# Gated attention and feed-forward block: scores over a stepped mask, three x1 buffers, small steps moved between engines, new orders and banks

### What is the reference?

```python
def block(x, ctx, g_x, g_f):
    q = layernorm(x) @ Wq.T
    k, v = split(ctx @ Wkv_expand.T)
    p = softmax(where(causal, q @ k.T / sqrt(32), min))     # per head
    x = x + tanh(g_x) * ((p @ v) @ Wout.T)
    qx, sx, s = quantize(layernorm(x)[:, up_index])         # fp8 grid, scale per row
    g, u = qlinear(qx, w_gate), qlinear(qx, w_up)           # 512 -> 1408
    qt, st, s = quantize((silu(g) * u)[:, down_index])
    return x + tanh(g_f) * qlinear(qt, w_down)              # 1408 -> 512
```

### What does the change do?

The score tile of a pair of heads is laid out so that the causal mask is added to columns 0 to 127 and 256 to 383 of each bank, and the second query tile meets all 256 keys in one product in place of two. `x1` has three buffers. The split of the maxima goes from VectorE to GpSimd, with its sign moved into constant rows of -1 that a DMA writes beside the keys. The negative mean of the second norm is no longer a step: the factor goes into ScalarE's scale, and its consequences into later constants. The row scale `sx` goes from VectorE's gate step into ScalarE's silu. The row scale `st` is made on ScalarE. The mean of the first norm comes from ScalarE's accumulation with a scale. The PSUM bank tables and the order of the steps on all five engines are new; the loop begins at -8.

```diff
     NF = TT * CF
     RING = 6
+    NX = 3
...
+        minus_ones = sb("minus_ones", [3 * TT * NH, P], BF16)
...
-        x1 = [sb(f"x1_{i}", [P, TT, H]) for i in range(2)]
-        sum2 = sb("sum2", [P, TT])
+        x1 = [sb(f"x1_{i}", [P, TT, H]) for i in range(NX)]
+        sum2 = sb("sum2", [P, NX, TT])
...
-        score_pair = (pairs[2], pairs[1], pairs[0], pairs[2], pairs[0], pairs[1], pairs[0], pairs[1])
-        shifted_pair = (pairs[3], pairs[0], pairs[2], pairs[3], pairs[2], pairs[0], pairs[3], pairs[0])
-        turn_bank = bank[3]
-        weighted_bank = (bank[3], bank[6])
-        sum_bank = bank[4]
+        score_pair = (pairs[2], pairs[1], pairs[0], pairs[1], pairs[0], pairs[1], pairs[0], pairs[1])
+        shifted_pair = (pairs[3], pairs[2], pairs[3], pairs[2], pairs[3], pairs[0], pairs[2], pairs[3])
+        turn_bank = bank[6]
+        weighted_bank = (bank[2], bank[0])
+        sum_bank = bank[3]
...
+            def keys_ones(i):
+                sp.wait_ge(const, N_CONST_FIRST)
+                sp.dma_start(K4[i][96:99, :, :].rearrange("r h (t s) -> r (h t) s", t=TT), minus_ones[:, :]).then_inc(k_ones[i], 16)
...
+            def max_parts(b):      # GpSimd
+                pool.wait_ge(max_done, 8 * b + 8)
+                m = mx[:, :, :].rearrange("p h t -> p (h t)")
+                chained(pool.tensor_copy(m_parts[:, 0, :], m))
+                chained(pool.tensor_tensor(m_rest[:, :], m, m_parts[:, 0, :], ALU.subtract))
+                chained(pool.tensor_copy(m_parts[:, 1, :], m_rest[:, :]))
+                pool.tensor_tensor(m_parts[:, 2, :], m_rest[:, :], m_parts[:, 1, :], ALU.subtract).then_inc(parts_done, 1)
...
                 for h in range(2):
-                    pe.matmul(w[:, h * 512:h * 512 + 2 * P], identb[:, :], causal2[:, :, :].rearrange("p a k -> p (a k)"),
-                              start=True, stop=False, skip_group_check=True)
+                    diagonal = w[:, h * 512:h * 512 + 512].rearrange("p (a k) -> p a k", a=2)[:, :, 0:P]
+                    pe.matmul(diagonal, identb[:, :], causal2[:, :, :], start=True, stop=False, skip_group_check=True)
...
-                    pe.matmul(w[:, tok(4 * h)], q0, k0, start=False, stop=True, skip_group_check=True)
-                    pe.matmul(w[:, tok(4 * h + 1)], q1, k1, start=False, stop=True, skip_group_check=True)
-                    last = pe.matmul(w[:, tok(4 * h + 2)], q1, k0, start=True, stop=True)
+                    pe.matmul(w[:, tok(4 * h)], q0, K4[b % 2][0:96, head, 0:P], start=False, stop=True, skip_group_check=True)
+                    last = pe.matmul(w[:, h * 512 + P:h * 512 + 3 * P], q1, K4[b % 2][0:96, head, :],
+                                     start=False, stop=True, skip_group_check=True)
...
-                act.activation(cx[:, t, :], x1[b % 2][:, t, :], ACT.Identity, bias=mean_minus2[:, t:t + 1]).then_inc(cx_done, 1)
+                act.activation(cx[:, t, :], x1[b % NX][:, t, :], ACT.Identity, bias=sum2[:, b % NX, t:t + 1],
+                               scale=-float(H)).then_inc(cx_done, 1)
...
-                act.activation(g, g, ACT.Silu).then_inc(silu_done, 1)
+                act.activation(g, g, ACT.Silu, scale=sx[:, chunk(n)[0]:chunk(n)[0] + 1]).then_inc(silu_done, 1)
...
+            def scale_t(b, t):     # ScalarE
...
+                act.activation(st[:, t:t + 1], tm[:, t:t + 1], ACT.Identity, scale=sx[:, t:t + 1]).then_inc(st_done, 1)
...
-            def keys_ones(i):      # VectorE
-                dve.memset(K4[i][96:99, :, :], 1.0).then_inc(k_ones[i], 1)
...
-                dve.scalar_tensor_tensor(out=gs[:, n % 3, 0:width(n)], in0=gate_bank[n][:, 0:width(n)], scalar=sx[:, t:t + 1],
-                                         in1=gate_scale[:, f], op0=ALU.mult, op1=ALU.mult).then_inc(gs_done, 1)
+                dve.tensor_tensor(gs[:, n % 3, 0:width(n)], gate_bank[n][:, 0:width(n)], gate_scale[:, f], ALU.mult).then_inc(gs_done, 1)
...
-                dve.scalar_tensor_tensor(out=st[:, one], in0=tm[:, one], scalar=1.0 / FP8_MAX, in1=sx[:, one],
-                                         op0=ALU.mult, op1=ALU.mult)
```

More of the change, by code:

```diff
@@ L163, in gated_block_kernel @@
         x_in, c_in = sem("x_in"), sem("c_in")
-        x1_in = [sem(f"x1_in{i}") for i in range(2)]
+        x1_in = [sem(f"x1_in{i}") for i in range(NX)]
         k_stacked, q_stacked, m_stacked = sem("k_stacked"), sem("q_stacked"), sem("m_stacked")
@@ L357, in _ @@
             sp.dma_start(gates[0:1, 0:1], g_x.rearrange("(a n) -> a n", a=1)).then_inc(gates_in, 16)
             sp.dma_start(gates[0:1, 1:2], g_f.rearrange("(a n) -> a n", a=1)).then_inc(gates_in, 16)
-            for k in range(-6, NB + 1):
+            for k in range(-8, NB + 2):
+                at(k + 1, stack_queries, 1)
+                at(k + 1, stack_queries, 2)
+                if k == 1:
+                    scales_in(2)
+                at(k + 2, turn_x, 0)
+                at(k + 3, load_c)
@@ new lines, in _ @@
+                at(k, turn_qx, 1)
+                if k == -7:
+                    unit_loaded(1)
+                at(k + 2, stack_keys, 0)
+                if k == -3:
+                    load_w_out()
+                    keys_ones(0)
+                if k == -7:
+                    unit_loaded(2)
+                if k == -1:
+                    scales_in(0)
+                    scales_out(1)
+                if k == -2:
+                    scales_out(0)
+                at(k + 2, stack_keys, 1)
@@ L584, in _ @@
                     unit_loaded(12)
-                    scales_ready(0)
+                if k == -4:
+                    unit_rounded(6)
+                at(k, normalised_low, 1)
+                if k == -2:
                     unit_rounded(9)
[L587 to L591, removed]
+                    unit_loaded(13)
+                at(k - 1, added, 0)
+                if k == -7:
+                    unit_loaded(5)
@@ new lines, in _ @@
+                at(k, rstd2_made)
+                if k == -1:
+                    unit_rounded(12)
+                if k == -2:
+                    unit_rounded(10)
+                at(k + 3, scales1)
+                if k == -7:
+                    unit_loaded(6)
+                if k == -2:
+                    unit_loaded(14)
+                at(k + 1, max_parts)
+                at(k - 1, added, 1)
+                at(k, up_scaled, 0)
+                if k == -2:
+                    unit_loaded(15)
@@ L594, in _ @@
+                at(k + 1, causal_part, 1)
+                if k == -1:
+                    unit_rounded(13)
+                at(k + 1, causal_part, 2)
                 if k == -2:
[L595 to L598, removed]
+                    scales_ready(2)
+                at(k + 1, causal_part, 3)
+                at(k + 1, causal_part, 4)
                 if k == -3:
-                    unit_loaded(10)
@@ L962, in _ @@
+            for k in range(-8, NB + 1):
+                if k == -3:
+                    attention_weights(8)
+                at(k + 1, values, 1)
+                if k == 0:
+                    unit_turned(14)
                 at(k - 1, down, 0)
-                if k == -6:
-                    attention_weights(1)
                 at(k + 1, scores, 0)
-                if k == -5:
-                    attention_weights(3)
                 at(k + 1, scores, 1)
                 at(k + 1, scores, 2)
-                if k == -3:
-                    attention_weights(6)
@@ L976, in _ @@
                     unit_turned(15)
+                at(k, projected, 1)
+                if k == -4:
+                    attention_weights(6)
+                at(k, projected, 2)
+                at(k, projected, 3)
+                at(k + 1, scores, 3)
+                at(k + 2, keys, 0)
+                at(k + 2, keys, 1)
+                at(k + 1, scores, 4)
+                at(k + 2, queries, 0)
+                at(k - 1, down, 1)
+                if k == -8:
+                    attention_weights(0)
@@ new lines, in _ @@
+                at(k + 1, scores, 5)
+                at(k + 2, keys_rest, 0)
+                at(k + 1, scores, 6)
+                at(k + 2, queries, 1)
+                at(k + 1, scores, 7)
+                at(k + 2, keys_rest, 1)
+                at(k, gate_products, 0)
+                at(k, up_products, 0)
+                if k == -3:
+                    attention_weights(9)
+                at(k, gate_products, 1)
+                if k == -4:
+                    attention_weights(7)
+                if k == -8:
+                    unit_turned(0)
+                    attention_weights(1)
@@ new lines, in _ @@
+                at(k, gate_products, 2)
+                at(k + 1, turned_maxima)
+                at(k, gate_products, 3)
+                at(k, gate_products, 4)
+                at(k, up_products, 1)
+                if k == -5:
+                    unit_turned(4)
+                at(k, gate_products, 5)
```

(190 more changed lines are left out.)

952 lines of the change are left out of this document (345 added, 607 removed).

### Where does the old version spend its time?

The page is one execution under the profiler, slowest core; times in us unless marked ns, Lnnn a source line. Parts: engine busy times, 40 slices in busy tenths (PEclk is TensorE's granted clock), DMA queues, the critical chain, the costliest instruction groups (busy, mean ns, idle before and its releaser), DMA issues.

```text
span 867.8 us, 16289 instructions
## 1 busy us (share of the span) xinstructions
PE 719.1 (83%) x6398; PEld 449.5 (52%) x6398; DVE 744.2 (86%) x1336; ACT 547.1 (63%) x939; POOL 463.2 (53%) x485
## 2 busy tenths in 40 slices
PE   1426777889898989898989899999989898998863
PEld 1324545556564646565656565555656565654421
DVE  7988818689898989898989899898989898999875
ACT  3668356658585767767675849485858585655440
POOL 2767142555646473828292928374655646455541
PEclk9988679899999999999999999999999999999987
DMA  8449539574736472736565645555564635352212
GB/s 284 130 111 181 76 71 137 83 120 97 133 83 131 83 141 61 143 86 123 107 115 103 127 97 120 99 110 114 111 119 93 138 80 104 73 97 55 59 36 57
DMA packets 146656, 93.09 MB, mean 107 GB/s; under 512 B 113556, under 2 KB 118676, under 8 KB 146580
## 3 DMA queue, kind: packets, MB, share of 16 engines
q1 hardware_dynamic: 143188, 85.89, 49.7%
q0 software_dynamic: 1808, 5.77, 2.7%
q10 hardware_dynamic: 1584, 0.39, 0.2%
HBM read 31.86 MB, written 8.40 MB: 46 GB/s over the span
## 4 chain that ended last, share of the span: by engine, by line
PE 40%; POOL 26%; DVE 24%; issue 3%; DMA 3%; ACT 2%; ACTq 1%; POOLq 0%; SPq 0%; DVEq 0%
PE pair L618 21%; POOL PT L510 14%; POOL room L528 6%; PE pair L850 3%; PE pair L851 3%; PE pair L846 3%; DVE rsum L1509 3%; DVE wmax L1393 2%; PE pair L760 2%; DVE mx L1496 2%; POOL x L532 2%; DVE room L1474 2%; DVE R L1520 2%; PE pair L822 2%; DVE room L1341 2%
## 5 line engine op out<-in xcount | busy, mean ns | idle before, releaser
L528 POOL TENSOR_TENSOR room<-room,up_scale 128x512 f32<-128x512 f32 (+1 forms) x96 | 111.4, 1180 | 113.1 <-ACT room L1186 112.7
L510 POOL TENSOR_SCALAR_AFFINE_SELECT PT<-PT 128x512 f32<-128x512 f32 x128 | 141.2, 1133 | 10.0 <-ACT PT L1162 9.5
L1162 ACT ACTIVATE PT<-pair 128x768 f32<-128x768 f32 x128 | 96.4, 809 | 14.5 <-PE pair L797 9.4
L618 PE MATMUL pair<-WgT,room 128*128 128x512 bf16 (+1 forms) x384 | 94.5, 379 | 9.2 <-DMA room<-room 9.2
L618 PE MATMUL pair<-WuT,room 128*128 128x512 bf16 (+1 forms) x384 | 92.5, 363 | 6.3 <-DVE room L1588 6.3
L618 PE MATMUL pair<-xT,WqTh 128*128 128x256 bf16 x512 | 91.1, 280 | 4.3 <-DVE mx L1496 4.3
L1581 DVE SCALAR_TENSOR_TENSOR room<-pair,sx,gate_scale 128x512 f32<-128x512 f32 (+1 forms) x96 | 67.6, 705 | 30.1 <-PE pair L618 25.3
L618 PE MATMUL pair<-WdT,room 128*128 128x512 bf16 x352 | 83.5, 387 | 8.0 <-DMA room<-room 7.5
L1496 DVE TENSOR_REDUCE mx<-pair 128x2 f32<-128x512 f32 x128 | 87.2, 681 | 0.0
L822 PE MATMUL pair<-PT,V 128*32 128x256 f32 (+1 forms) x1024 | 55.1, 333 | 36.3 <-POOL PT L510 36.2
L1186 ACT ACTIVATE room<-room 128x512 f32<-128x512 f32 (+1 forms) x96 | 56.6, 590 | 38.6 <-DVE room L1581 25.8
(11 more groups left out here) (139 smaller groups left out, 1990.0 us busy)
## 6 DMA issues: line engine op xcount, KB each, us to landing
xin<-in_x_dram SPq DMA_DIRECT2D x16, 512.0 KB
K<-kh SPq DMA_DIRECT2D x32, 256.0 KB
Q<-qh SPq DMA_DIRECT2D x32, 256.0 KB, 5.2
x<-in_x_dram SPq DMA_DIRECT2D x16, 512.0 KB, 5.3
out_dram<-x SPq DMA_DIRECT2D x16, 512.0 KB, 3.1
K<-kl SPq DMA_DIRECT2D x16, 256.0 KB
Q<-ql SPq DMA_DIRECT2D x16, 256.0 KB, 5.6
room<-in_L_ffn_w_down_dram SPq DMA_DIRECT2D x4, 704.0 KB, 6.6
```

The costliest lines, as they stand in the source:

```text
L510: pool.affine_select(out=view, in_=view, compare_op=ALU.is_ge, fill=0.0, base=0, pattern=[[0, 2], [0, 2], [1, P]], channel_multiplier=-1). ...
L528: pool.tensor_tensor(g, g, up_scale[:, chunk(n)[1]], ALU.mult).then_inc(slw_done, 1)
L618: last = pe.matmul(out_ap, lhs, rhs, start=(fresh and n == 0), stop=(n == len(terms) - 1), skip_group_check=not fresh)
L1162: act.activation(head_columns(ring(b, c), 0, 384), head_columns(shifted_pair[c][:, :], 0, 384), ACT.Exp, scale=SCALE).then_inc(exp_done, 1)
```

### How fast was the old version?

| | before |
|---|---|
| time, median of 3 | 867.05 us (862.45 to 867.85) |
| profiled execution, its time | 869.72 us |
| profiled execution, its span | 867.8 us |
| TensorE matmul busy | 719.1 us, 83% |
| VectorE busy | 744.2 us, 86% |
| ScalarE busy | 547.1 us, 63% |
| GpSimd busy | 463.2 us, 53% |
| the chain that ended last, by engine | TensorE 40%, GpSimd 26%, VectorE 24% |

### Did it help?

Faster: a run takes 4.8% less time than it did.

The changed kernel takes 824.05 us (median of 4 runs, 821.52 to 827.38) against 866.75 us for the kernel before (4 runs on the same chip). The ratio is 0.952, with a 95% interval of 0.947 to 0.957: 42.7 us less, 4.8%.

A forecast was written before the change was run, and what follows sets the result against it. It took a chain from GpSimd to TensorE to VectorE and back as the bound, no engine quite full. 1.8 us a batch over 15 batches, 27 us, plus 2 us of setup: 867 - 29 = 838 us, range 815 to 862 us.

The forecast's parts named there:

- a chain from GpSimd over TensorE to VectorE: Steady part: TensorE and VectorE near full, neither quite the bound; a chain from GpSimd through both and back sets the pace.
- the stretch up to the last cut: GpSimd between last silu chunks and the values' products: the added step, root and context's low part leave it, 2.73 us together.
- The third, the addition of 1.23 us: GpSimd's added step, claimed to leave the stretch between the last silu chunks and the values' products, 1.23 us.
- 1.8 us a batch: Gain counted from about 2.2 us net of chain a batch; over 15 batches 27 us.
- 2 us of setup: Setup: the ones written by DMA and the new setup order were to give 2 us more.
- 2.1 us a batch off VectorE: VectorE: two st steps of 0.684 us and four steps near 0.173 us go, together 2.1 us a batch.
- a chain shortened in one place: Chain of a batch: another soon replaces it, so 1.8 us was counted of about 2.2 us net.
- TensorE had 4.5 us a batch to give: TensorE in the steady part: only 4.5 us of idle time a batch, which limits the gain.
- The 0.5 us more for the split on GpSimd: Split of the maxima on GpSimd: slower there than on VectorE, estimated to add 0.5 us to the chain.
- The way to the other side: GpSimd awaits the last maximum, silu's chunks queue, TensorE lacks banks: 1 us a batch more, 883 us; slower by over 1%: 0.08.
- the new score tile takes little from TensorE: TensorE's score products: the columns stay and only the count of products falls, so little is saved.

### Why was the prediction right, and where its size was off?

The main cause of the 42.7 us: TensorE is busy for some 41.5 to 41.9 us a batch in the kernels run here, and the kernel before left it idle for 3.7 us a batch, chiefly because GpSimd's causal cuts, which the products with the values wait for, came late. Those waits fell from 36.2 us to 4.4 us in all. The new order has fewer GpSimd steps ahead of the cuts, and VectorE's steps have been thinned out, so that the round trip through VectorE is shorter too. What TensorE waited for, from the trace of each kernel (us in the whole run; the up product is VectorE's multiplication of the gated part with the up part of the feed-forward, which reads the PSUM banks that TensorE needs next):

| kernel | time | for GpSimd's cuts | for VectorE's up product |
|---|---|---|---|
| before | 866.75 | 36.2 | 14.7 |
| before, two GpSimd steps moved out from ahead of and between the cuts | 844.5 | 7.2 | 14.9 |
| before, VectorE's small steps moved or folded | 853.5 | 26.8 | 4.2 |
| before, both | 831.2 | 7.4 | 4.2 |
| before, the two wide VectorE steps that hold the cuts replaced by reductions | 832.9 | none listed | 14.9 |
| changed | 824.05 | 4.4 | 0.6 |
| changed, VectorE's small steps put back | 844.1 | 3.4 | 7.5 |

Each part takes away the wait that it was made for, and the thinning of VectorE some of the other as well.

- That no engine was full and that a chain from GpSimd over TensorE to VectorE set the period: right. In the trace before, GpSimd stands on the chain for 17 us of a batch, and TensorE rose from 90.20 to 98.76 us busy in 100 us.
- That GpSimd steps moved out of the stretch up to the last cut pay in full: right for the two that were moved alone. They are 2.1 us a batch, and the period fell by 2.0 us, from 45.6 to 43.6 us. The third, the addition of 1.23 us, was not moved alone.
- That the change is worth 1.8 us a batch, 29 us in all with 2 us of setup: the term that was mis-sized. It measured 3.5 us a batch, 42.7 us in all. That the forecast of 838 us came within 14 us is in part luck: it multiplied by 15 batches, and 15 times the measured 3.5 us would be 52 us. The last two of the 15 periods were short already in the kernel before (43.3 and 41.5 us) and took 42.1 and 43.7 us after. The prediction took 2.1 us a batch off VectorE (2.4 us went by the traces) and then left them out of the sum, and it held back 0.4 us for "a chain shortened in one place". But VectorE's steps stand on the chain too: moved or folded alone they gave 14 us, with the two GpSimd moves 37 us, and put back in the changed kernel, in one order of them, they cost 18 to 20 us.
- It did not look at the length of the cuts. 57 of 128 were held beside wide VectorE steps, at 1.75 us on average where a free one takes 0.63 us. With the lifting and the subtraction, two of those steps, replaced by reductions of one input and nothing else changed, the kernel before ran in 832.9 us. In the changed kernel 17 are held, for 1.02 us on average. Fewer held cuts are not needed for most of the gain: with the two GpSimd moves and the folded VectorE steps in the old orders 45 were still held at 831.2 us. How much they add to the rest stays open.
- That TensorE had 4.5 us a batch to give: somewhat too much. Over a whole period of 45.63 us it was busy for 41.94 us, so 3.7 us were idle; the 90.20 us in 100 us are of two periods and a part of a third. At 42.1 us a batch with 41.48 us busy 0.6 us are left.
- The 0.5 us more for the split on GpSimd: the four steps are 0.21, 0.24, 0.21 and 0.24 us there against some 0.17 to 0.19 us each on VectorE, so about 0.2 us more in all, and in the changed kernel the split is not on the chain of the batch that was read.
- The way to the other side, silu's chunks behind a GpSimd that waits for the last maximum, did not come at a cost: GpSimd waited 17.6 us for the maxima in the whole run, about 1 us a batch, but TensorE waited for the split only once, 2.1 us. (The 883 us given for it take 16 batches, where the forecast takes 15.)
- That the new score tile takes little from TensorE, as the columns stay: right. With the old tile put back in the changed kernel it took 823.8 us.

What is left, 831.2 to 824.05 us, or some 4 us by the ratios to the kernel before (0.957 and 0.952, whose intervals touch), comes with the rest of the orders, the banks and the third `x1` buffer; these were not run alone, and which of them gives it stays open. The setup's 2 us can't be told: the first reciprocal came at 129.3 us before and 125.9 us after, but between 126.1 and 130.6 us in four other kernels that share the old setup order.

### What carries over to other kernels?

When two engines are some 90% busy and none is full, take the busiest one (here TensorE, some 41.5 us a batch), and sum its waits by releaser: look first at the wait that comes many times and grows with the batches. On the releaser's engine, move whatever isn't urgent to behind the urgent steps; two reordered steps gave 23 us here. Count full periods from the trace before multiplying a gain by the number of batches: the first and the last ones can be of another length. Compare shortest, median and longest time of one instruction form: where the same step takes 0.63 us or 2.04 us, look at what ends just before the long ones do, and don't go by the mean (1.13 us here), which describes neither.

### What did the runs show of the hardware?

- A causal cut on GpSimd (an affine select over 128x512) takes 0.63 us, and up to 2.04 us when it meets a VectorE step over 128x1408 that reads two SBUF inputs. Beside a reduction over the same 128x1408, which reads one, it keeps its 0.63 us, and with reductions in place of those steps one cut of 128 was over 0.9 us. Beside the scaling over 128x1408 from bf16 to bf16, which reads one SBUF input too, 14 cuts took 0.92 to 1.01 us. The Trainium skill says of this, in SBUF — State Buffer, section "SBUF: two separate sides", that VectorE and GpSimd share a pair of ports as an exclusive lock, which a VectorE instruction takes if it runs in a 2-port mode or has two SBUF inputs (the latter only against a GpSimd instruction that reads SBUF), and that the later one waits for the whole of the other. The traces agree: in the kernel before all 57 long cuts end 0.49 to 0.50 us after the end of a VectorE step, somewhat less than a cut's free length; so does the cut that starts at 443.45 us, after the lifting of 443.11 us.
- It goes both ways. The `st` step of VectorE, 128x1 elements, took 0.16 us at its shortest and 1.03 us at its longest in the kernel before, the long ones beside an up-scale step of GpSimd of 0.99 us that started about 0.02 us from it. Put back in the changed kernel's order the same step took 0.23 us on average, where it took 0.68 us before: two thirds of what this step cost VectorE before was waiting, not work.
- Of a cut and a lifting that begin close together either can be the one that waits: in the changed kernel a lifting that starts at 427.15 us takes 2.15 us in place of 1.68 us and the cut at 427.19 us its 0.64 us. It is the one with the earlier start in the trace that waited, so starts this close (0.04 us) don't tell which of the two will:

```profile
427.15 2.15 DVE L1592 SCALAR_TENSOR_TENSOR room<-room,tmult 128x1408 f32<-128x1408 f32 x1
```

```profile
427.19 0.64 POOL L527 TENSOR_SCALAR_AFFINE_SELECT PT<-PT 128x512 f32<-128x512 f32 x1 [0.48 <-ACT PT L1148]
```
